# Rounding the feed-forward weights in six halves instead of three wholes

### What does this kernel compute?

```python
def _quantized_matmul(x, w, scale):
    wq = w.astype(jnp.float8_e4m3fn).astype(x.dtype)
    return jnp.einsum('bsi,io->bso', x, wq) * scale

x = x + jnp.tanh(g_xattn[0]) * attention(layernorm(x), ctx, ctx, gamma)   # 8 heads of 16
h = layernorm(x)
fuse = silu(_quantized_matmul(h, gate_w, gate_scale)) * _quantized_matmul(h, up_w, up_scale)
x = x + jnp.tanh(g_ffn[0]) * _quantized_matmul(fuse, down_w, down_scale)
```

### What does the change do?

Each weight is handled as two halves of 128x768 elements. VectorE extracts the binades of one half after the split in each of batches 1 to 6; GpSimd rounds one half in each of its batches 2 to 7. The semaphores count to six.

```diff
+HALF = HT * I // 2
-            def rounded(m):
-                raw, exp = w_all[:, m], w_exp[:, m]
-                to = wd[:].rearrange("p t n -> p (t n)") if m == WD else w_gu[:, m]
-                pool.wait_ge(w_exp_ok, m + 1)
+            def rounded(k):
+                m, part = k // 2, slice(HALF * (k % 2), HALF * (k % 2 + 1))
+                raw, exp = w_all[:, m, part], w_exp[:, m, part]
+                to = wd[:].rearrange("p t n -> p (t n)")[:, part] if m == WD else w_gu[:, m, part]
+                pool.wait_ge(w_exp_ok, k + 1)
                 nc.gpsimd.tensor_tensor(raw, raw, exp, ALU.add).then_inc(w_sum, 1)
-                pool.wait_ge(w_sum, m + 1)
+                pool.wait_ge(w_sum, k + 1)
                 nc.gpsimd.tensor_tensor(to, raw, exp, ALU.subtract).then_inc(w_ok, 1)
...
-                if b in (4, 6, 8):
-                    rounded((b - 4) // 2)
+                if 2 <= b < 8:
+                    rounded(b - 2)
...
-            def binades(m):
-                raw, exp = w_all[:, m], w_exp[:, m]
+            def binades(k):
+                m, part = k // 2, slice(HALF * (k % 2), HALF * (k % 2 + 1))
+                raw, exp = w_all[:, m, part], w_exp[:, m, part]
                 v.wait_ge(w_in[m], 16)
...
                 if b in (0, 3, 7):
                     stats_group({0: 2, 3: 3, 7: 4}[b])
-                if b in (4, 5, 6):
-                    binades(b - 4)
+                if 1 <= b < 7:
+                    binades(b - 1)
                 if b in (7, 11, 15):
                     v.wait_ge(coef_ok, 1)
                     reciprocals((b - 7) // CH)
...
-                        pe.wait_ge(w_ok, 3)
+                        pe.wait_ge(w_ok, 6)
```

More of the change, by code:

```diff
@@ L518, in binades @@
                                         ALU.bitwise_and).then_inc(w_and, 1)
-                v.wait_ge(w_and, m + 1)
+                v.wait_ge(w_and, k + 1)
                 nc.vector.tensor_scalar(exp, exp, E4M3_MIN_EXP, E4M3_MAGIC,
```

### Where does the old version spend its time?

How to read it: one execution, slowest core, us unless ns; L and a number is a source line. 1 busy time by engine, 2 the same in 40 slices (tenths; PEclk the granted TensorE clock), 3 DMA queues, 4 the chain that set the end, 5 groups by cost and what they waited for, 6 DMA issues and landing times.

```text
span 236.6 us, 4642 instructions
## 1 busy us (share of the span) xinstructions
PE 213.8 (90%) x1760; PEld 127.8 (54%) x1760; DVE 169.9 (72%) x327; ACT 125.4 (53%) x241; POOL 129.4 (55%) x148
## 2 busy tenths in 40 slices
PE   0959999997997999999999999999969996999981
PEld 0436555663564555655655655345746763676661
DVE  3887858999799759758885772524775769664864
ACT  2015755853655458556755764356745652754430
POOL 5943514499399089954369200238545696648440
PEclk9967999997998899999999999799999999999999
DMA  5799001100022023013131131122231002002022
GB/s 177 236 357 341 24 0 47 44 17 33 20 78 87 3 64 122 7 49 118 44 108 49 46 86 55 51 91 69 74 97 40 1 1 89 3 0 89 4 89 89
DMA packets 19783, 17.75 MB, mean 75 GB/s; under 512 B 4016, under 2 KB 19248, under 8 KB 19760
## 3 DMA queue, kind: packets, MB, share of 16 engines
q1 hardware_dynamic: 19760, 17.44, 23.1%
HBM read 11.02 MB, written 6.42 MB: 74 GB/s over the span
## 4 chain that ended last, share of the span: by engine, by line
PE 69%; DVE 16%; issue 5%; POOL 5%; ACT 2%; DMA 1%; POOLq 1%; SPq 0%; DVEq 0%; ACTq 0%
PE ps L656 20%; PE ps L699 14%; PE ps L722 12%; PE ps L669 10%; DVE neg_max L498 7%; PE ps L765 5%; PE ps L672 4%; DVE nm_parts L510 2%; POOL f_lo L386 2%; PE ps L686 2%; PE ps L683 2%; DVE stats L536 1%; POOL x_sb L342 1%; POOL u_n L339 1%; DVE fu L609 1%
## 5 line engine op out<-in xcount | busy, mean ns | idle before, releaser
L420 ACT ACTIVATE p_t<-ps 128x512 f32<-128x512 f32 x128 | 70.5, 599 | 55.5 <-PE ps L672 55.5
L656 PE MATMUL ps<-km,qn 32*128 32x512 f32 x256 | 91.3, 673 | 8.8 <-POOL qn L307 5.8
L498 DVE TENSOR_REDUCE neg_max<-ps 128x2 f32<-128x512 f32 x128 | 80.8, 683 | 24.4 <-PE ps L656 24.1
L669 PE MATMUL ps<-qm,c_sb 32*128 32x512 f32 x256 | 92.3, 659 | 0.5 <-ACT p_t L420 0.5
L722 PE MATMUL ps<-w_exp,w_gu 128*128 128x512 f16 x192 | 46.4, 386 | 4.1 <-DVE fu L609 2.3
L656 PEld LDWEIGHTS ps<-km,qn 32*128 32x128 f32 x256 | 35.4, 200 | 25.8 <-DVE neg_max L498 12.2
L386 POOL TENSOR_TENSOR f_lo<-fu,f_hi 128x512 fp32r<-128x512 f32 x23 | 29.3, 1277 | 25.7 <-ACT f_hi L438 25.7
L672 PE MATMUL ps<-max_t,sel 4*128 4x256 bf16 x256 | 43.1, 270 | 0.0
L300 POOL TENSOR_SCALAR km<-c_sb,mask 128x256 f32<-128x256 f32 x32 | 15.8, 507 | 44.6 <-PE ps L656 43.1
L669 PEld LDWEIGHTS ps<-qm,c_sb 32*128 32x128 f32 x256 | 34.3, 190 | 2.7 <-issue 1.8
L672 PEld LDWEIGHTS ps<-max_t,sel 4*128 4x128 bf16 x256 | 20.8, 95 | 25.9 <-issue 20.8
(11 more groups left out here) (65 smaller groups left out, 200.2 us busy)
## 6 DMA issues: line engine op xcount, KB each, us to landing
u_scr<-u_sb SPq DMA_DIRECT2D x32, 128.0 KB
u_n<-u_scr SPq DMA_DIRECT2D x16, 128.0 KB
r_n<-r_scr SPq DMA_DIRECT2D x16, 128.0 KB
out_x<-p_t SPq DMA_DIRECT2D x16, 128.0 KB, 1.8
x_sb<-in_x SPq DMA_DIRECT2D x3, 512.0 KB, 8.6
c_sb<-in_ctx SPq DMA_DIRECT2D x3, 512.0 KB, 8.7
w_all<-in_L_ffn_gate_w SPq DMA_DIRECT2D x1, 768.0 KB, 9.1
w_all<-in_L_ffn_up_w SPq DMA_DIRECT2D x1, 768.0 KB, 9.5
```

What stands on the lines that cost most here:

```text
L420: nc.scalar.activation(p_t[:, b % 2, i, :], ps[:, PS_ST + n % BANKS, :], ACT.Exp, scale=DH ** -0.5).then_inc(exp_ok, 1)
L498: nc.vector.tensor_reduce(neg_max[:, b % 2, at:at + PAR], ps[:, s_bank(n), :].rearrange("p (e l) -> p e l", e=PAR), axis=AX.X, op=ALU.max, ...
L656: nc.tensor.matmul(ps[:, s_bank(n), :], qn[rows, b % 2, P * t:P * (t + 1)], km[rows, b % 2].rearrange("p e l -> p (e l)"), start=True, sto ...
L669: nc.tensor.matmul(ps[:, bank, :], c_sb[rows, b, P * t:P * (t + 1)], qm[rows, b % 4].rearrange("p e l -> p (e l)"), start=True, stop=False)
```

### How long did it take before?

| | |
|---|---|
| time, median of two runs | 237.69 us |
| the profiled execution's own time, and its span | 238.42 us, 236.6 us |
| busy: TensorE, VectorE, ScalarE, GpSimd | 213.8, 169.9, 125.4, 129.4 us |
| mean granted TensorE clock | 0.963 |
| L517 and L520, three each | 0.95 to 1.17 us, 1.12 us |
| L331 and L333, three each | 3.42 to 3.44 us |

### What did the forecast say?

The prediction took TensorE, always busy at 8.13 us a batch, as the bound where the change acts. Losses of 7.1 us against 6.95 us gained meant no change: 238.0 us, 8 in 10 between 232.0 and 241.5.

### Did it help?

Slower: a run takes 1.6% more time than it did.

The changed kernel takes 240.9 us (median of 11 runs, 239.31 to 243.14); the kernel before, timed beside it, 237.21 us (10 runs, 234.16 to 241.71). The ratio is 1.0165, with a 95% interval of 1.0114 to 1.0217: slower by some 1.7%. Executions over 1.5% above the fastest of their kernel are left out of this ratio and stay in the medians and ranges. The span of the profiled execution grew from 236.6 to 239.4 us.

The account below looks back on a forecast made before the run.

Parts of the forecast that it names:

- The old loss goes: Attention batches, 29.97 to 101.96 us: halved roundings end before the next split of the maxima, so 6.95 us is gained.
- The new collision in batch 3: Batch 3: GpSimd's halves hold VectorE's statistics and binades until near 43.2 us; the next reduces come 3.3 us late.
- Batch 7: Batch 7: VectorE's statistics and reciprocals run against the last rounding half, about 2.5 us lost.
- Batch 1 and the clock: Batch 1's added binades and the clock after the stalls: put at 1.3 us lost together.
- no change: Whole kernel: 7.1 us lost against 6.95 gained, so 238.0 us; chance of staying within 2% 0.71.
- a clock that falls in both stalls: Slower case: both stalls lower the clock, 1.63 us each, and batch 1 stalls too: 241 us.

### Why was the prediction right, and which of its terms was too small?

The main cause of the slower time, shown: in two batches GpSimd starts a half of the rounding just before small VectorE instructions, which then wait for its end; the reduces of the maxima come late, and TensorE stands idle for 2.60 us in batch 3 and 1.90 us in batch 7. These two collisions cost 5.17 and 2.47 us; with 2.07 us of smaller losses the changed kernel loses 9.71 us, where the old collisions had cost 6.95. With all halves in the same batches, but started only when VectorE had done, the kernel took 231.92 us, 0.9781 of the kernel before, where the change gave 1.0165: by the two ratios 3.8%, some 9 us.

- **The old loss goes: right.** The prediction counted 6.95 us that the kernel before lost because a whole GpSimd subtract held the split of the maxima (VectorE's small step once a batch), and took all of it as gained. In the changed kernel no split takes over 0.42 us, where it took 2.02. With GpSimd's halves alone, away from the statistics, and VectorE's binades whole, the three batches with binades took 8.12 to 8.13 us, and the kernel 231.66 us. The Trainium skill, page "SBUF — State Buffer", section "Who interferes with whom", says: "A DVE instruction with two SBUF inputs contends with a GpSimd instruction that reads SBUF". By that the split (two SBUF inputs) waits for the subtract, and the trace agrees: 2.02 us in the kernel before, beside a subtract of 3.43 us. Beside a GpSimd power of 128x4 elements, which took 1.02 us, a later split took only 0.19.
- **The new collision in batch 3: right, in order and in size.** The prediction had the 128x4 instruction of the statistics arrive just after GpSimd's add, with a margin of 0.3 us, the binades end near 43.2 us, and the maxima come 3.3 us late. In the trace the margin was 0.29 us; that instruction took 1.55 us instead of 0.17 and the second binade instruction 2.04 instead of 0.56, ending at 44.38 us, in a stage that started 1.19 us later. That is 2.86 us of holding, beside the 0.6 us that batch 3 takes too long even without it: 3.46 us.
- **Batch 7: right.** The prediction put statistics and reciprocals against the last rounding half there, at 2.5 us. Measured: 2.75 us over 8.13, of which 0.28 stays when the rounding is moved away, so the collision is worth 2.47 us. The clock stayed up, and the holding (1.38 and 1.08 us in two instructions) is all of it.
- **Batch 1 and the clock, put at 1.3 us together: too small.** This is the mis-sized term. From its split to the next, batch 1 takes 7.10 us with a half of the binades behind it, 6.36 in the kernel before and 6.26 with the binades whole in later batches, so 0.7 to 0.8 us. And batch 3 lost 5.77 us where the holding and the 0.6 us explain 3.46: some 2.3 us more went with the clock, whose mean in that batch was 0.75. TensorE's busy time there agrees: 11.30 us against 8.73 with the rounding moved away. Together some 3.1 us instead of 1.3. Another 0.4 us of the later start of the stage has no cause shown. So 9.71 us were lost in place of 7.1.
- **The outcome: inside the range, but not "no change".** The forecast of 238.0 us was the difference of two nearly equal sums, 7.1 us lost against 6.95 gained; it was 2.9 us low against the median of 240.9, and the interval of the ratio, 1.0114 to 1.0217, excludes no change. The prediction also gave 241 us for a clock that falls in both stalls, at 1.63 us each, with a stall in batch 1. That figure is near, partly by luck: in the profiled execution the clock fell in one stall, for some 2.3 us, and stayed at 1.00 in the other.
- **The order, and not the load, decides.** The same halves in the same batches cost 5.17 and 2.47 us when GpSimd is first by 0.3 us, and nothing when it waits 1.3 to 1.6 us for VectorE. The Trainium skill, in the same page and section, says "Issue order, not op shape, decides who blocks." The trace agrees. But which instructions are held at all does depend on the operation: aggregations of the statistics that started beside the same add took 0.15 us each, as elsewhere.

What stays open is how much of the clock's part each execution pays; the 2.3 us are those of the profiled one (241.14 us, mean clock 0.955). Of the eleven timed executions of the changed kernel five took 239.31 to 240.01 us at 0.983, three 240.9 to 241.67 at 0.955 to 0.964, and three 242.97 to 243.14 at 0.971 to 0.977, so the mean clock doesn't order them either. The 6.95 us too are those of one execution, of 238.42 us, while the kernel before ran from 234.16 to 241.71. With GpSimd's rounding taken out of batch 3 alone the kernel took 237.14 us where 234.6 was expected; its executions lie apart in the same way.

### What carries over to other kernels?

Cutting a GpSimd instruction in halves removes a collision only for what no longer meets it; look in both timelines, batch by batch, for what the moved halves start just ahead of. When a long GpSimd instruction and small VectorE instructions share a batch, let GpSimd wait for the semaphore of the last small one: here that cost GpSimd 1.3 to 1.6 us of idle time that it had, and returned some 9 us. Only some of VectorE's instructions need this care: here tensor_scalar and tensor_tensor instructions on SBUF tiles were held by the rounding, while the aggregations were not, nor the reduces of the maxima from PSUM (eight took 5.09 us beside the late rounding, and 5.09 without one).

### What did the runs show that was not expected?

- Equal waits of TensorE, unequal clocks: after 1.90 us of idle time in batch 7 the changed kernel's batch took 10.88 us at clock 1.00; with GpSimd's rounding taken out of batch 3 alone, the same 1.90 us were followed, in the slowest of ten executions, by 13.50 us at 0.76 and 9.98 us at 0.81.
- Kernels without the long waits also lie closer together: the three of them, four executions each, lie within 231.43 and 233.78 us, while the changed kernel runs from 239.31 to 243.14 (eleven executions) and the kernel before from 234.16 to 241.71 (ten). With so few executions that is a hint.
- The holding goes both ways: in batch 3 GpSimd's subtract took 2.14 us instead of 1.81, with VectorE's first binade instruction running when it started. In the kernel before, GpSimd's two masked queries took 2.14 us beside VectorE's whole binades, and 0.93 elsewhere.
